# Transposes of the normalised x by DMA from the third batch on, with six places for transposed tiles

### Which function is being tuned?

```python
h = layernorm(x)                                  # x is 8192 x 2048
q = rms_norm(h @ Wq.T)                            # 16 heads of 128
k = rms_norm(h @ Wk.T); v = h @ Wv.T              # 4 key/value heads of 128
y = softmax(q @ k.T * 128**-0.5) @ v              # every row sees all 8192 keys
vn = v / norm(v); y = y - sum(y * vn) * vn
x = x + layernorm(y @ Wo.T)
x = x + layernorm(expert_ffn(layernorm(x)))       # silu(gate) * up, down, with LoRA experts
```

### What was edited?

From batch 2 on (tiles 8 to 63) a tile of `xn` is transposed by one DMA, SBUF to SBUF, on the queue that also loads x. TensorE's transposes and VectorE's copies of these tiles go. `xnT_sb` has six places of a tile each: an even batch takes the places 0 to 3, an odd one 4, 5, 2, 3. So the last two tiles of a batch wait for the keys of the batch before (`kq_done`), the first two for the keys of the batch before that. A `xn` buffer is free again when its DMA has landed (`xT_in`). In every batch all four tiles' values come ahead of the keys, and the last sum of squares of a batch is moved behind the next batch's first values. Keys of odd batches lie in another order of tiles, and `pos` puts the values in the same order. The constants move down, to make room.

```diff
+    xnT_sb = at(R0 + 57344, "xnT_sb", [128, 6 * D], BF16)
+    xnTs = xnT_sb[:, :].rearrange("p (s c q) -> p s c q", s=6, c=NCB)
+    place = lambda t: (0, 1, 2, 3, 4, 5, 2, 3)[t % 8]
+    pos = lambda t: t if t < NMY or t % 8 < 4 else t + (2 if t % 4 < 2 else -2)
...
     def sync(s):
+        def x_load(t):
+            if t >= NALL:
+                return
+            if t >= 2:
+                s.wait_ge(xn_done, t - 1)
+            s.dma_start(out=xa[t % 2][:, :], in_=x_my[t * 128:(t + 1) * 128, :]).then_inc(x_in[t % 2], 16)
+        def x_turn(t):
+            if t >= NALL:
+                return
+            s.wait_ge(xn_done, t + 1)
+            if t >= NMY + 4:
+                s.wait_ge(kq_done, JOB["k", t // 4 - (1 if t % 4 >= 2 else 2), NKV - 1] + 1)
+            s.dma_start_transpose(out=xnTs[:, place(t), :, :], in_=xn[t % 2][:, :]).then_inc(xT_in[t % 2], 16)
...
+        for b in range(2, NB):
+            t = 4 * b
+            if b != 4:
+                x_turn(t + 2)
+                x_turn(t + 3)
+            x_load(t + 6)
+            x_turn(t + 4)
+            x_load(t + 7)
+            x_turn(t + 5)
+            x_load(t + 8)
+            x_load(t + 9)
+            if b == 3:
+                x_turn(t + 6)
+                x_turn(t + 7)
...
     def vector(v):
...
+            scale(i - 1)
+            for k in range(5, 8):
+                x_stats(t + k)
+            scale(i)
+            x_stats(t + 8)
+            scale(i + 1)
+            scale(i + 2)
...
     def scalar(a):
-            if t >= 2:
+            if 2 <= t < NMY + 2:
                 a.wait_ge(xtr_done, 2 * (t - 1))
+            if t >= NMY + 2:
+                a.wait_ge(xT_in[t % 2], 16 * ((t - NMY) // 2))
             a.activation(xn[t % 2][:, :], xa[t % 2][:, :], AF.Identity, ...
...
+            root(i - 1)
+            x_norm(t + 4)
             v_out(t)
+            x_norm(t + 5)
             v_out(t + 1)
-            x_norm(t + 5)
             v_out(t + 2)
+            x_norm(t + 6)
+            v_out(t + 3)
+            x_norm(t + 7)
             square(i)
             square(i + 1)
             root(i)
-            x_norm(t + 6)
             square(i + 2)
             root(i + 1)
             square(i + 3)
             root(i + 2)
-            v_out(t + 3)
-            root(i + 3)
...
     def tensor(te):
+            if t >= NMY:
+                te.wait_ge(xT_in[t % 2], 16 * ((t - NMY) // 2 + 1))
...
-            x_transposes(t + 1)
+            if b < 2:
+                x_transposes(t + 1)
             v_mm(t)
-            if b == 4:
+            if b >= 1:
                 squares_sum(i - 1)
...
             v_mm(t + 2)
...
+            v_mm(t + 3)
...
             job(i)
...
-            x_transposes(t + 4)
-            for k in range(1, NKV):
-                job(i + k)
-                squares_sum(i + k - 1)
-            v_mm(t + 3)
-            squares_sum(i + NKV - 1)
+            job(i + 1)
+            squares_sum(i)
+            job(i + 2)
+            squares_sum(i + 1)
+            job(i + 3)
+            squares_sum(i + 2)
```

More of the change, by code:

```diff
@@ L53, in build @@
 def build():
-    nc = bass.Bass("TRN2", target_bir_lowering=False)
+    nc = bass.Bass("TRN2", target_bir_lowering=False, dynamic_dma_scratch_size=8192)
     x_my = nc.dram_tensor("x_my", [NT, D], F32, kind="ExternalInput").ap()
@@ L86, in at @@
         return nc.alloc_sbuf_tensor_at(name, shape, dt, offset=off)
-    CONST0 = 16512
+    CONST0 = 8320
     R0 = CONST0 + 1792
@@ L111, in build @@
     xn = [at(R0 + 49152 + 4096 * i, f"xn{i}", [128, D], BF16) for i in range(2)]
[L112 to L115, removed]
+    xnT_sb = at(R0 + 57344, "xnT_sb", [128, 6 * D], BF16)
+    xnTs = xnT_sb[:, :].rearrange("p (s c q) -> p s c q", s=6, c=NCB)
+    place = lambda t: (0, 1, 2, 3, 4, 5, 2, 3)[t % 8]
+    pos = lambda t: t if t < NMY or t % 8 < 4 else t + (2 if t % 4 < 2 else -2)
+    sq_sb = [at(R0 + 81920 + 1024 * i, f"sq_sb{i}", [128, 512], BF16) for i in range(2)]
+    qst = [at(R0 + 83968 + 1024 * i, f"qst{i}", [128, 512], BF16) for i in range(2)]
+    rr_sb = at(R0 + 86016, "rr_sb", [128, 512], F32)
     KV_sb = at(KV0, "KV_sb", [128, NKV * 2 * NT], BF16)
@@ L207, in build @@
     xtr_done, xnT_done = sem("xtr_done"), sem("xnT_done")
+    xT_in = [sem(f"xT_in{i}") for i in range(2)]
     v_done, vev_done = sem("v_done"), sem("vev_done")
@@ L251, in build @@
     for b in range(NB):
-        if 1 <= b <= 2:
-            USES.append(("vn", 4 * b - 1))
+        if b >= 1:
+            USES.append(("job", JOB["k", b, 0] - 1))
         if b < 2:
-            USES += [("vn", 4 * b + k) for k in range(3)]
-        USES += [("job", JOB["k", b, j]) for j in range(NKV)]
+            USES += [("vn", 4 * b + k) for k in range(4)]
+        USES += [("job", JOB["k", b, j]) for j in range(NKV - 1)]
         if b == 3:
-            USES += [("job", Q0 + k) for k in range(2 * NH)]
+            USES += [("job", Q0 - 1 + k) for k in range(2 * NH)]
+    USES.append(("job", len(JOBS) - 1))
     FREED = {k: i + 1 for i, k in enumerate(USES)}
@@ L281, in sync @@
     def sync(s):
[L283 to L287, removed]
+        def x_load(t):
[11 more added lines that the diff above has]
+            s.dma_start_transpose(out=xnTs[:, place(t), :, :], in_=xn[t % 2][:, :]).then_inc(xT_in[t % 2], 16)
+        for t in range(10):
+            x_load(t)
+        for t in range(8, 10):
+            x_load(t + 2)
+            x_turn(t)
+        x_load(12)
+        x_load(13)
+        s.wait_ge(ssq_free, FREED["vn", NMY - 1])
+        s.dma_start(out=cat(vnd, 2 * NKV), in_=vnT_own).then_inc(vn_stored, 16)
+        for b in range(2, NB):
[12 more added lines that the diff above has]
+                x_turn(t + 7)
                 for k in range(2 * NH):
@@ L292, in sync @@
                                 in_=qst[k % 2][:, :]).then_inc(q_stored[k % 2], 16)
-            if t >= 2:
-                s.wait_ge(xn_done, t - 1)
-            s.dma_start(out=xa[t % 2][:, :], in_=x_my[t * 128:(t + 1) * 128, :]).then_inc(x_in[t % 2], 16)
         for k in range(2):
@@ L408, in xT_out @@
                 return
-            b, k = divmod(t, 4)
             for r in range(2):
                 v.wait_ge(xtr_done, 2 * t + r + 1)
[L412 to L420, removed]
+                v.tensor_copy(KVp[:, 2 * r:2 * r + 2, 2048:6144].rearrange("p k (c q) -> p k c q", c=4)[:, :, :, t * 128:(t + 1) * 128],
+                              tp_ps[r][:, :].rearrange("p (k c q) -> p k c q", k=2, c=4)).then_inc(xnT_done, 1)
         def scale(i):
@@ L461, in vector @@
             t = 4 * b
[L462 to L468, removed]
+            i = JOB["k", b, 0]
             if b < 2:
+                xT_out(t + 1)
+                if b == 1:
+                    scale(i - 1)
+                xT_out(t + 2)
                 vn_scale(t)
[L471 to L475, removed]
+                if b == 1:
+                    x_stats(8)
+                xT_out(t + 3)
                 vn_scale(t + 1)
@@ L479, in vector @@
                 vnT_out(t + 1)
-            x_stats(t + 6)
-            if b < 2:
+                x_stats(4 if b == 0 else 9)
+                vn_scale(t + 3)
                 vnT_out(t + 2)
[L483 to L487, removed]
+                if b == 0:
+                    x_stats(5)
+                vnT_out(t + 3)
+                scale(i)
+                if b == 0:
+                    xT_out(4)
+                else:
+                    x_stats(10)
+                scale(i + 1)
+                x_stats(6 if b == 0 else 11)
+                scale(i + 2)
+                x_stats(7 if b == 0 else 12)
+                continue
+            scale(i - 1)
+            for k in range(5, 8):
+                x_stats(t + k)
+            scale(i)
+            x_stats(t + 8)
+            scale(i + 1)
+            scale(i + 2)
             if b == 3:
                 for k in range(2 * NH):
-                    scale(Q0 + k - 1)
+                    scale(Q0 - 1 + k)
         scale(len(JOBS) - 1)
@@ L675, in v_out @@
                 a.wait_ge(vn_stored, 16)
-            a.activation(KVh[:, :, NT + t * 128:NT + (t + 1) * 128], cat(v_ps[t % 2][:, :], NKV), AF.Copy).then_inc(vev_done, 1)
+            a.activation(KVh[:, :, NT + pos(t) * 128:NT + (pos(t) + 1) * 128], cat(v_ps[t % 2][:, :], NKV), AF.Copy).then_inc(vev_done, 1)
         def v_norm(t):
@@ L700, in scalar @@
         a.activation(nshift[:, 0:1], consts_sb[:, C_EPS_LN:C_EPS_LN + 1], AF.Exp)
-        x_norm(0)
-        x_norm(1)
-        x_norm(2)
+        for t in range(3):
+            x_norm(t)
         for b in range(NB):
             t = 4 * b
-            x_norm(t + 3)
-            if 1 <= b <= 2:
-                v_norm(t - 1)
-            v_out(t)
-            if b == 4:
[L711 to L714, removed]
+            i = JOB["k", b, 0]
+            if b < 2:
+                x_norm(3 if b == 0 else 7)
+                v_out(t)
```

(99 more changed lines are left out.)

### What does the profiler show before the change?

How to read it: one execution, slowest core, us unless ns; L and a number is a source line. 1 busy time by engine, 2 the same in 40 slices (tenths; PEclk the granted TensorE clock), 3 DMA queues, 4 the chain that set the end, 5 groups by cost and what they waited for, 6 DMA issues and landing times.

```text
span 2895.2 us, 42029 instructions; the slowest of 8 cores (2881.3 to 2895.2 us)
## 1 busy us (share of the span) xinstructions
PE 2800.4 (97%) x15098; PEld 1235.7 (43%) x15098; DVE 871.3 (30%) x1409; ACT 1492.4 (52%) x1892; POOL 100.4 (3%) x167
## 2 busy tenths in 40 slices
PE   4789999999999999999999999999999999999998
PEld 2344444554333333333333333544444444444443
DVE  3451355654123323233222233650000000000005
ACT  3554566655899999999999997330000000000011
POOL 0000000000000000000000000001000000011100
PEclk8999999999999999999999999999999999999999
DMA  8370133332000000042000000745334333439535
GB/s 197 110 189 30 61 129 132 119 144 77 19 5 8 5 5 5 5 79 47 5 5 19 5 34 1 176 118 97 65 72 73 73 65 66 73 72 143 75 53 189
DMA packets 73637, 205.79 MB, mean 71 GB/s; under 512 B 12936, under 2 KB 42120, under 8 KB 61904
## 3 DMA queue, kind: packets, MB, share of 16 engines
q0 software_dynamic: 50080, 91.91, 19.4%
q1 hardware_dynamic: 23072, 111.16, 11.1%
q10 hardware_dynamic: 288, 0.04, 0.0%
HBM read 272.97 MB, written 22.02 MB: 102 GB/s over the span
## 4 chain that ended last, share of the span: by engine, by line
PE 92%; DMA 3%; ACT 2%; DVE 2%; issue 2%; ACTq 0%; DVEq 0%; POOL 0%; SPq 0%; POOLq 0%
PE S_ps L938 16%; PE yT_ps L952 15%; PE opb L1080 10%; PE gu L1051 10%; PE gu L1063 10%; PE kq_ps L874 9%; PE v_ps L847 6%; PE dn_ps L961 5%; PE cps L1019 4%; DMA xa<-x_my 2%; PE tp_ps L830 2%; DVE bst L400 1%; PE ssq_ps L881 1%; PE gu L1067 1%; PE t_ps L1034 1%
## 5 line engine op out<-in xcount | busy, mean ns | idle before, releaser
L744 ACT ACTIVATE P_sb<-S_ps 128x1024 bf16<-128x1024 f32 x1024 | 968.0, 1028 | 91.3 <-PE S_ps L938 87.8
L938 PE MATMUL S_ps<-qth,KV_sb 128*128 128x512 bf16 x2048 | 611.7, 380 | 1.8 <-DVE KV_sb L434 1.8
L952 PE MATMUL yT_ps<-P_sb,KV_sb 128*128 128x512 bf16 x2048 | 609.0, 379 | 0.3 <-ACT P_sb L744 0.3
L801 ACT ACTIVATE hid<-gu 128x512 bf16<-128x512 f32 x86 | 51.4, 597 | 574.5 <-PE gu L1068 574.5
L1051 PE MATMUL gu<-xn2T,wg_sb 128*128 128x512 bf16 x1376 | 312.5, 380 | 3.4 <-DMA wu_sb<-wu_r 3.4
L1063 PE MATMUL gu<-xn2T,wu_sb 128*128 128x512 bf16 x1376 | 311.0, 379 | 0.0
L938 PEld LDWEIGHTS S_ps<-qth,KV_sb 128*128 128x128 bf16 x2048 | 179.4, 98 | 292.0 <-issue 114.2
L1080 PE MATMUL opb<-wdq_sb,hid 128*128 128x512 bf16 x1376 | 302.4, 379 | 0.0
L952 PEld LDWEIGHTS yT_ps<-P_sb,KV_sb 128*128 128x128 bf16 x2048 | 196.5, 98 | 247.9 <-issue 19.7
L615 DVE TENSOR_TENSOR hid<-hid,gu 128x512 bf16<-128x512 bf16 x86 | 59.2, 688 | 579.0 <-ACT hid L801 579.0
L847 PE MATMUL v_ps<-wv_sb,xnT_sb 128*128 128x512 bf16 x896 | 206.6, 384 | 0.0
(11 more groups left out here) (122 smaller groups left out, 1959.7 us busy)
## 6 DMA issues: line engine op xcount, KB each, us to landing
xa<-x_my SPq DMA_DIRECT2D x72, 1024.0 KB, 5.0
wg_sb<-wg_r POOLq DMA_DIRECT2D x43, 512.0 KB, 5.1
wu_sb<-wu_r POOLq DMA_DIRECT2D x43, 512.0 KB, 7.0
wdq_sb<-wd POOLq DMA_DIRECT2D x40, 512.0 KB, 8.9
KV_sb<-wq_r POOLq DMA_DIRECT2D x16, 512.0 KB, 9.4
wo_sb<-woT POOLq DMA_DIRECT2D x4, 2048.0 KB, 35.0
out<-xa SPq DMA_DIRECT2D x8, 1024.0 KB, 5.1
x2r<-out SPq DMA_DIRECT2D x8, 1024.0 KB, 5.6
```

The costliest lines, as they stand in the source:

```text
L744: a.activation(P_sb[G % 8][:, :], S_ps[SLOT[G]][:, :], AF.Exp).then_inc(e_done, 1)
L938: mm = te.matmul(S_ps[SLOT[i]][:, j * 512:(j + 1) * 512], KVh[:, h // NKV, kt * 128:(kt + 1) * 128], qth[h % 2][:, qb * 512:(qb + 1) * 512 ...
L952: mm = te.matmul(yT_ps[:, :], KVh[:, kvh, NT + kt * 128:NT + (kt + 1) * 128], P_sb[G % 8][:, j * 512:(j + 1) * 512], start=(kt == 0), stop ...
```

### How fast was the old version?

| | before |
|---|---|
| median of 3 runs | 2896.3 us |
| the profiled execution | 2896.78 us |
| its span, slowest core (all 8: 2881.3 to 2895.2) | 2895.2 us |
| TensorE matmul busy | 2800.4 us, 97% |
| VectorE busy | 871.3 us, 30% |
| ScalarE busy | 1492.4 us, 52% |
| TensorE's share of the chain that ended last | 92% |
| the chain's share in the transposes of x (line 830) | 2% |
| hardware DMA queue | 111.16 MB, 11.1% of 16 engines' span |

### What was predicted before the run?

TensorE was taken to bound the changed stage; 2896 less 56 us saved plus 14 us for late loads left about 2854 us. Predicted: 2852 us, range 2834 to 2895.

### What happened to the run time?

New time over old: 1.0236, so slower.

The kernel after takes 2964.72 us (median) against 2895.94 us: ratio 1.0236, 95% interval 1.0216 to 1.0256, so it is slower by about 69 us.

A forecast was written before the change was run, and what follows sets the result against it.

The forecast's parts named there:

- what goes from TensorE: TensorE: transposes of 56 tiles at 0.89 us, 50 us; sum of squares' wait for VectorE, 0.5 us a batch, 6 us.
- the allowance for late loads: ScalarE: a late load holds the squares and with them TensorE; 1 us a batch allowed in 14 batches.
- forecast gain: Late batches on TensorE: about 28.6 us each instead of 32.66; upper bound 56 us, a little under 2%.
- the transpose: DMA queue: 512 KB per tile, taken as some 5 us, estimated from 1 MB loads landing in 5.0 us.
- the way named as the strongest to a slower kernel: Transposes of 8 us or more make TensorE wait 5.6 us in each of 14 batches: 78 us against 56 saved, 2918 us.

The follow-up runs named there:

- both edits: Kernel after with ScalarE's squares ahead of the last normalisation and copies of values ahead of the normalisations of t+4 and t+5: 2906.93 us, ratio 1.0003.

### Why was the prediction wrong?

**The main cause.** ScalarE works in program order, and the change put the squares of a batch's first key jobs behind the normalisation of the last tile ahead. That tile comes late: its load waits for a buffer, then for a DMA transpose (some 5 us of the issuing engine) and then lands in a median of 5.9 us instead of 4.9. TensorE so waited 67.7 us for squares, and a late batch took 37.75 us instead of 32.66. With that one normalisation moved behind the squares and all else of the change kept, the kernel took 2894.47 us instead of 2964.72: 70 us, the whole of the loss of 69 us.

**Right: what goes from TensorE.** The prediction took 0.89 us of transposes per tile and a wait of 0.5 us per batch away, leaving 28.6 us a batch. A late batch after the change, less its waits and its slowed matmuls, has 28.9 us.

**Wrong: the allowance for late loads.** The prediction named the mechanism, a late load that holds the squares and with them TensorE, and allowed 1 us a batch. It measured, in a late batch, 5.2 us of waiting for squares, 1.9 us for copies of values and 1.8 us of slower matmuls, 8.9 us a batch. This is the term that turned a forecast gain into a loss: the kernel took 125 us more than the 2840 that the savings alone would have left, where 14 were allowed. It was taken from landing times singly; what sets it is the whole loop from the end of one batch's keys to the next one's squares: a sum of squares, a normalisation, a transpose, a load, the statistics and one more normalisation.

**Mis-sized: the transpose.** Put at 5 us, it landed in a median of 7.2 us in the late batches, and the loads beside it landed later too. Landing times, min/median/max, of the transposes of the kernel after from 353 to 760 us, then medians of the loads from 480 to 700 us, before and after:

```profile
DMA to landing us min/median/max: 4.3/7.2/10.0
...
xa<-x_my SPq DMA_DIRECT2D x26, 1024.0 KB, 4.9
...
xa<-x_my SPq DMA_DIRECT2D x24, 1024.0 KB, 5.9
```

The transposes and loads share the DMA engines, as 220 us of the late batches show (busy us of TensorE, its weight loads, VectorE, ScalarE and GpSimd, then granted clock, DMA share, GB/s). The kernel before:

```profile
480.00:700.00 220.00, 216.40 (x1307) 109.68 (x1306) 127.04 (x242) 135.83 (x213) 0.00 (x0) 1.00 0.37 131
```

The kernel after:

```profile
480.00:700.00 220.00, 177.38 (x756) 76.80 (x765) 84.62 (x168) 118.79 (x187) 0.00 (x0) 0.92 0.67 166
```

The change with a plain copy in place of each transpose, one core:

```profile
480.00:700.00 220.00, 188.08 (x853) 83.21 (x862) 93.99 (x187) 135.39 (x211) 0.00 (x0) 1.00 0.53 187
```

The change took the DMA share from 0.37 to 0.67. With the loads of x on a queue of their own, none waiting behind a transpose, a load took 4.3 us of all 16 engines instead of 3.1 before the change, one took 14.13 us to land, and the kernel 3003.24 us, ratio 1.0391: what the transposes take from the loads is not just a place in the queue. The Trainium skill, "DMA: Bandwidth & Descriptors", section "Issuing engines are not separate DMA queues", says that DMAs started by different engines run on the same 16 DMA engines and interleave; the trace agrees, with that landing of 14.13 us.

**Did not happen: the way named as the strongest to a slower kernel,** that TensorE would wait for the transposes of a batch's third and fourth tiles. The kernel after shows no such wait; all of TensorE's new waits in late batches are for ScalarE. That the kernel came out slower all the same does not bear this way out. Only with the copies of values put ahead of the normalisations does one such wait appear, 7.8 us in the third batch. With that swap TensorE no longer waited for the copies, but its wait for the squares grew to 93.3 us and the kernel took 2981.13 us: waits on one loop do not add up, and only the one that closes the loop pays.

**Order or late tile?** Both are needed. With the transposes left on TensorE and ScalarE's order alone changed in the same way, the kernel before lost 11 us (ratio 1.0038). With the order kept and each transpose made a plain copy, the wait for the squares fell from 5 to about 2 us a batch on the fastest core, and attention started there 57 us earlier than after the change. With the transposes kept and the one normalisation moved behind the squares, the loss was gone.

**Where the forecast gain went.** With squares and copies both moved ahead, a late batch took 30.68 us (others up to 31.5) instead of the 28.6 forecast, and the ratio was 1.0003 (0.9976 to 1.003). The chain there runs through two loads of x in a row and their statistics on VectorE instead of through TensorE; that this is what holds the batch is read from the chain and was not isolated. On every core the 12 late batches took 375 to 377 us instead of 394 to 396: 19 us of the 49 forecast. Some 7 us of that go in the batches ahead of them: the query jobs start at 220 to 228 us, depending on the core, instead of 213 to 222, though the third batch starts 11 us earlier. After the change alone they start at 232 to 236. How much of this belongs to the query weights' loads, which run at the same time, stays open. The six cores that kept their clock end at 2873 to 2883 us, where the eight cores before the change end at 2881 to 2895. The time is that of the slowest core, though, and in the profiled execution two cores ran their query jobs at a granted clock of 0.85 where the others had 1.00; the slower of the two ended last, at 2899.3 us.

### What carries over to other kernels?

When work moves from a busy engine to DMA, follow the whole loop that its buffers close, through every engine's program order, and not the landing time alone; on an engine that works in order, put what the bottleneck waits for ahead of what waits for a DMA. Before cutting a wait of the bottleneck, see in the chain whether it closes the loop: here 67.7 us of waits were worth 70 us, and another 33 us nothing. Where a load and a transpose competed, a second queue did not part them: the kernel took 3003.24 us.

### What did the runs show of the hardware?

A DMA transpose of 512 KB, SBUF to SBUF, is dear. From the shares above, 26 loads in 0.37 x 220 us make 3.1 us of all 16 engines for a load of 1 MB. A load and a transpose together take 6.1 us (24 of each in 0.67 x 220 us), a load and a plain copy of the same 512 KB 4.5 us (26 of each in 0.53 x 220 us). The transpose so takes 1.7 us more than the copy; if a load still takes 3.1 us, an estimate is 3.0 us for a transpose and 1.4 us for a copy. The issuing engine is held 5.15 us (median) by a transpose and 0.47 us by a copy (ns min/median/max, from 353 us on; the kernel after, then the one with plain copies, core 4):

```profile
L305 SPq DMA_TRANSPOSE xnT_sb<-xn x42: 1683/5148/6222, 362.3 to 743.6; - x42
...
L305 SPq DMA_DIRECT2D xnT_sb<-xn x43: 464/466/1992, 353.0 to 709.3; - x43
```

The transposes went as small packets: of the kernel after, in this stretch, the DMA view shows

```profile
DMA packets 52316, 36.62 MB, mean 166 GB/s; under 512 B 49360, under 2 KB 49360, under 8 KB 49360
```

or about 2,060 packets under 512 B for each of the 24 transposes. The Trainium skill, "Advanced Engine Details and Errata", section "X-Bar Transpose (TRN2)", says that transposing DMAs are as fast as regular ones. The trace does not agree: 1.7 us more of engine time than a plain copy of the same bytes.

TensorE's clock: in the late batch shown above, the granted clock was 1.00 ahead of the wait of 5.22 us, 0.77 over the stretch that holds it (562.0 to 568.9 us), 0.50 in the next 2.1 us, which is the lower level, 1.2 GHz instead of 2.4, and 1.00 again from 574.5 us. The 16 matmuls behind that wait took 5.42 us instead of 3.62, and behind a wait of 2.43 us, in the kernel with plain copies, 5.30 us. Behind one of 1.94 us they took 3.61 us. But so they did, in the kernel with both edits, behind one of 2.77 us, where the clock stayed at 1.00:

```profile
385.87 0.38 PE L945 MATMUL ssq_ps<-sq_sb,ones_sb 128*128 128x512 bf16 x1 [2.77 <-ACT sq_sb L730]
386.08 3.61 PE L938 MATMUL kq_ps<-xnT_sb,wk_sb 128*128 128x512 bf16 x16
```

So the length of one wait alone does not tell whether the clock falls. Over 220 us of late batches the granted clock was 0.92 with the waits for squares and 1.00 before the change. The batch paid for the wait and then again for the slower matmuls behind it.
